# Shared activations and four score banks from head 32 on, one input transfer in another queue, small operations moved between engines, new orders

**Profiler page.** One profiled execution on the slowest core, in us unless ns is written; L12 is line 12 of the kernel. 1 busy time (PEld: TensorE's weight loads), 2 busy tenths in 40 slices (PEclk: granted clock), 3 DMA queues, 4 the chain that ended last, 5 costly groups with the idle time before them and its releaser, 6 DMA issues.

```text
span 92.6 us, 2924 instructions; the slowest of 8 cores (90.3 to 92.6 us)
## 1 busy us (share of the span) xinstructions
PE 79.4 (86%) x1153; PEld 52.1 (56%) x1153; DVE 66.7 (72%) x130; ACT 60.3 (65%) x126; POOL 42.9 (46%) x110
## 2 busy tenths in 40 slices
PE   5769999899898898789999999997999969988500
PEld 2058533434474566546777677665787747976300
DVE  4205865999899879088999999739641778797661
ACT  4501237454499677976897798697989948795400
POOL 7402780071860100120274446426248627999980
PEclk9999999999999999999999999999999999999965
DMA  1797399300000445100000000000000000000001
GB/s 27 135 228 239 48 149 123 40 7 0 2 0 2 65 71 82 28 5 0 0 9 0 11 2 0 7 2 1 7 1 7 2 27 0 0 7 0 0 28 57
DMA packets 4100, 3.28 MB, mean 35 GB/s; under 512 B 968, under 2 KB 3560, under 8 KB 4088
## 3 DMA queue, kind: packets, MB, share of 16 engines
q1 hardware_dynamic: 2936, 2.16, 11.1%
q0 software_dynamic: 880, 0.82, 7.5%
q10 hardware_dynamic: 272, 0.13, 0.5%
HBM read 3.04 MB, written 0.26 MB: 36 GB/s over the span
## 4 chain that ended last, share of the span: by engine, by line
PE 57%; DVE 14%; ACT 12%; issue 5%; POOL 5%; DMA 4%; POOLq 1%; SPq 0%; ACTq 0%
PE aux_ps L578 14%; DVE negmax L869 10%; PE exp_ps L560 9%; PE max_ps L533 6%; DMA xt<-in_x_t 4%; PE max_ps L388 4%; ACT probs L752 4%; ACT probs L799 4%; PE aux_ps L403 3%; PE max_ps L560 2%; ACT kq_op L696 2%; DVE scaled L965 1%; POOL rstd L1133 1%; PE aux_ps L501 1%; PE max_ps L427 1%
## 5 line engine op out<-in xcount | busy, mean ns | idle before, releaser
L869 DVE TENSOR_REDUCE negmax<-max_ps 128x2 f32<-128x1024 f32 x32 | 37.7, 1214 | 4.5 <-PE max_ps L533 4.5
L752 ACT ACTIVATE probs<-exp_ps 128x512 f32<-128x512 f32 x40 | 22.2, 594 | 5.0 <-PE exp_ps L560 4.6
L578 PE MATMUL aux_ps<-probs,v_op 128*32 128x128 f32 x512 | 17.3, 276 | 0.2 <-ACT probs L799 0.2
L560 PE MATMUL exp_ps<-kq_op 64*128 64x128 bf16 x208 | 14.9, 218 | 1.7 <-ACT probs L752 1.3
L578 PEld LDWEIGHTS aux_ps<-probs,v_op 128*32 128x32 f32 x512 | 13.0, 109 | 2.4 <-issue 0.4
L533 PE MATMUL max_ps<-kq_op 64*128 64x512 bf16 x64 | 13.7, 381 | 0.7 <-DVE negmax L869 0.2
L560 PEld LDWEIGHTS exp_ps<-kq_op 64*128 64x128 bf16 x208 | 9.5, 94 | 7.3 <-issue 3.3
L1062 POOL CAST negpart<-negmax 128x8 bf16<-128x8 f32 (+1 forms) x8 | 1.5, 189 | 12.7 <-DVE negmax L869 12.7
L799 ACT ACTIVATE probs<-exp_ps 128x1024 f32<-128x1024 f32 x6 | 6.1, 1022 | 0.9 <-issue 0.8
L533 PEld LDWEIGHTS max_ps<-kq_op 64*128 64x128 bf16 x64 | 4.1, 93 | 4.7 <-ACT kq_op L696 1.1
L799 ACT ACTIVATE probs<-max_ps 128x1024 f32<-128x1024 f32 x6 | 6.1, 1024 | 0.4 <-PE max_ps L560 0.4
(11 more groups left out here) (211 smaller groups left out, 170.1 us busy)
## 6 DMA issues: line engine op xcount, KB each, us to landing
kq_op<-parts_q SPq DMA_DIRECT2D x8, 64.0 KB, 2.5
post_sb<-in_post SPq DMA_DIRECT2D x1, 460.0 KB, 6.6
spread_sb<-in_spread SPq DMA_DIRECT2D x1, 320.0 KB, 5.7
xt<-in_x_t SPq DMA_DIRECT2D x2, 128.0 KB, 4.1
upm<-in_up_main POOLq DMA_DIRECT2D x1, 256.0 KB, 3.9
dnm<-in_down_main POOLq DMA_DIRECT2D x1, 256.0 KB, 5.6
out_y<-y_out SPq DMA_DIRECT2D x4, 64.0 KB, 1.6
wk_sb<-in_w_k ACTq DMA_DIRECT2D x1, 128.0 KB, 2.8
```

What stands on the lines that cost most here:

```text
L560: m = mm(BANK[exp_bank(e)][:, P * t:P * (t + 1)], kq_op[rows, j, P * t:P * (t + 1)], kq_op[rows, j, SEQ + P * c:SEQ + P * (c + 1)], start= ...
L578: m = mm(pv_ps[rows:rows + VCOLS, P * a:P * (a + 1)], v_op[:, t, 2 * pair_of(a, i) + w, :], probs[:, q % RING, j, P * t:P * (t + 1)], star ...
L752: nc.scalar.activation(probs[:, q % RING, e % 4, :], BANK[exp_bank(e)], ACT.Exp, scale=SCALE)\
L869: nc.vector.tensor_reduce(negmax[:, n, :], max_ps[:, 2 * (n % 2):2 * (n % 2) + 2, :], AX.X, ALU.max, negate=True).then_inc(max_taken, 1)
```

**Old kernel.**

- time, median of 3: 93.68 us (93.61 to 93.83)
- the profiled execution's own time: 94.45 us
- its span, slowest core (core 5): 92.6 us
- spans of the eight cores: 90.3 to 92.6 us
- TensorE busy: 79.4 us, 86%
- VectorE busy: 66.7 us, 72%
- ScalarE busy: 60.3 us, 65%
- GpSimd busy: 42.9 us, 46%
- chain that ended last, by engine: TensorE 57%, VectorE 14%, ScalarE 12%, issue 5%, GpSimd 5%, DMA 4%

**Task.**

```python
q = q * cos + rotate_half(q) * sin
k = k * cos + rotate_half(k) * sin
attn = softmax(einsum('bhsd,bhtd->bhst', q, k) * sqrt(8))
out = einsum('bhst,bhtd->bhsd', attn, v)          # then @ Wo.T
x = layernorm(x + out)
scores = sigmoid(x @ gate_w.T)                    # top 2 of scores + bias
routed = sum over the 2 experts: relu((x * s) @ up.T)**2 @ down.T
shared = relu(x @ shared_up.T)**2 @ shared_down.T
y = layernorm(x + routed + shared)
```

**Modification.** The exponentials go in pairs from number 32 on (before: 40), and from the same number on their scores rotate over four banks, `ex0`, `ex1`, `mx0`, `mx1`. The first half of the input goes through ScalarE's DMA queue and the key weights through SyncE's (before: the other way round). Which half of the experts' outputs ScalarE scales is now a table: chunk 0's first half and chunks 1, 2, 3's second halves (before: the second halves of chunks 2 and 3). One copy of centred rows (`cv.2`) and one division of heads (`ob.1`) are VectorE's, those of chunk 3 (`oa.3`, `ob.3`) GpSimd's, and several squares, relus, bias additions and gate steps change engine. One filler matmul is added ahead of the projections and some behind them go. The orders of all engines are new.

```diff
-WARM, WAITING, PLACING = 5, 0, (3, 2, 2, 1)
+WARM, WAITING, PLACING = 5, 1, (3, 2, 2, 0)
 PE_ORDER = """
-kz.3 ma.0 mb.0 kz.3 ma.1 mb.1 pl.0 qr.0 ma.2 mb.2 ma.3 mb.3 ko.0 kz.2 ma.4 mb.4
...
-pv.2 ex.14 ex.15 nt.4 ex.16 ex.17 pv.3 ex.18 ex.19 ma.16 mb.16 ma.17 mb.17 ex.20 ex.21 pv.4
-ex.22 ex.23 ma.18 mb.18 cc.0 ma.19 mb.19 ex.24 ex.25 ct.0 ma.20 mb.20 ex.26 u0.0 pv.5 nt.5
-ma.21 ex.27 ex.28 mb.21 ma.22 mb.22 u1.0 pv.6 ma.23 ex.29 ex.30 mb.23 ga.0 ma.24 ex.31 ex.32
-mb.24 ma.25 mb.25 pv.7 nt.6 ma.26 ex.33 ex.34 mb.26 ys.0 ex.35 ma.27 mb.27 ex.36 u2.0 ex.37
-pv.8 ex.38 ma.28 mb.28 ex.39 cc.1 ex.40 ex.41 ma.29 mb.29 ct.1 pv.9 nt.7 ex.42 ex.43 ex.44
-ex.45 ga.1 ma.30 mb.30 ma.31 mb.31 pv.10 nt.8 ex.46 ex.47 ex.48 ex.49 y0.0 ex.50 ex.51 pv.11
-nt.9 ex.52 ex.53 ex.54 ex.55 y1.0 pv.12 ex.56 ex.57 ex.58 ex.59 cc.2 pv.13 ex.60 ex.61 ex.62
-ex.63 ct.2 pv.14 u2.1 u2.2 pv.15 ga.2 u0.1 u0.2 ct.3 u1.1 cc.3 u1.2 y0.1 u1.3 ga.3
-y1.1 u0.3 y0.2 y1.2 ys.1 u2.3 ys.2 ys.3 y0.3 y1.3 su.3
+kz.3 ma.0 mb.0 ma.1 mb.1 kz.2 pl.0 qr.0 ma.2 mb.2 wc.0 ma.3 mb.3 ko.0 kz.2 ma.4
...
+pv.2 ex.14 ex.15 nt.4 ex.16 ma.16 mb.16 ma.17 mb.17 ex.17 pv.3 ex.18 ex.19 ma.18 mb.18 ex.20
+ma.19 mb.19 ex.21 ex.22 ma.20 mb.20 ex.23 pv.4 ex.24 ex.25 ma.21 mb.21 pv.5 nt.5 ex.26 ex.27
+ma.22 mb.22 cc.0 ma.23 mb.23 ex.28 ex.29 ct.0 ma.24 mb.24 ex.30 u0.0 pv.6 nt.6 ex.31 ma.25
+mb.25 ma.26 mb.26 ex.32 u2.0 ex.33 pv.7 u1.0 ma.27 mb.27 ex.34 ex.35 ex.36 ex.37 ga.0 ma.28
+mb.28 ma.29 mb.29 pv.8 nt.7 ex.38 ex.39 ex.40 ex.41 ys.0 ex.42 ex.43 pv.9 nt.8 ex.44 ex.45
+ma.30 mb.30 ma.31 mb.31 y0.0 pv.10 ex.46 ex.47 ex.48 ex.49 y1.0 ex.50 ex.51 pv.11 nt.9 ex.52
+ex.53 ex.54 ex.55 cc.1 pv.12 cc.2 ex.56 ex.57 ex.58 ex.59 u2.1 pv.13 ct.1 ex.60 ex.61 ex.62
+ex.63 ct.2 pv.14 ga.1 pv.15 ga.2 u2.2 u0.1 u0.2 ct.3 u1.1 cc.3 u1.2 y0.1 u1.3 ga.3
+y1.1 y0.2 y1.2 u0.3 ys.1 u2.3 ys.2 ys.3 y0.3 y1.3 su.3
 """
 ACT_ORDER = """
-qa.0 ke.1 ke.2 qa.1 ke.3 qa.2 qa.3 oe.0 oe.1 oe.2 nr.0 oe.3 nr.1 wt.0 qe.0 qe.1
...
-r0.1 cd.3 q0.2 r1.1 cb.3 q1.2 r1.3 sr.3 gx.3 r0.3 q0.3 s1.2 r2.3 q2.3 s1.3
+ke.1 qa.0 qa.1 ke.2 qa.2 ke.3 qa.3 wt.0 oe.0 oe.1 oe.2 nr.0 oe.3 nr.1 qe.0 qe.1
...
+sr.0 gx.0 nr.7 pp.38 pp.40 pp.42 nr.8 pp.44 s0.0 pp.46 pp.48 pp.50 nr.9 pp.52 cv.1 pp.54
+pp.56 pp.58 cd.1 pp.60 cd.2 pp.62 sr.1 gx.1 sr.2 gx.2 r0.1 r0.2 cd.3 r1.1 cb.3 r1.2
+q1.2 sr.3 gx.3 s1.1 r0.3 s1.2 r2.3 q0.3 q2.3 s1.3
 """
 DVE_ORDER = """
...
-rm.10 rm.11 rm.12 rm.13 rm.14 rm.15 t1.0 rc.0 rm.16 t2.0 rm.17 rm.18 rm.19 rm.20 va.0 rm.21
-rm.22 rm.23 rm.24 rm.25 si.0 t1.1 ba.0 tp.0 rc.1 ix.0 rm.26 t2.1 rm.27 pk.0 rm.28 rm.29
-va.1 rm.30 rm.31 si.1 s0.0 tp.1 ix.1 pk.1 t1.2 rc.2 ob.2 oa.2 s1.0 t2.2 b2.0 a2.0
-va.2 no.0 r2.2 q2.2 t1.3 rc.3 oa.3 ob.3 t2.3 si.2 r0.2 tp.2 ix.2 va.3 pk.2 r1.2
-ca.3 s0.1 q1.3 s1.1 gd.3 s0.2 si.3 ba.1 bi.3 tp.3 ba.2 ix.3 pk.3 pa.3 ba.3 ff.3
-b2.1 s0.3 a2.1 b2.2 a2.2 b2.3 no.1 a2.3 no.2 no.3
+rm.10 rm.11 rm.12 rm.13 rm.14 rm.15 rm.16 rm.17 rm.18 t1.0 rm.19 rc.0 rm.20 t2.0 rm.21 rm.22
+rm.23 rm.24 va.0 rm.25 rm.26 t1.1 rm.27 rc.1 rm.28 rm.29 ob.1 si.0 t2.1 ba.0 tp.0 ix.0
+pk.0 pa.0 ff.0 rm.30 rm.31 s1.0 t1.2 rc.2 ob.2 oa.2 t2.2 b2.0 a2.0 cv.2 no.0 r2.1
+va.1 va.2 t1.3 si.1 rc.3 bi.1 tp.1 r2.2 t2.3 si.2 ix.1 q0.1 pk.1 q2.2 va.3 q0.2
+ca.3 s0.1 r1.3 bi.2 q1.3 tp.2 ix.2 pk.2 si.3 bi.3 ff.2 tp.3 s0.2 ix.3 ba.1 pk.3
+ba.2 pa.3 ff.3 ba.3 s0.3 b2.1 a2.1 b2.2 a2.2 no.1 b2.3 a2.3 no.2 no.3
 """
...
-HALVED = (2, 3)
-
-LATE = 40
-
-PAIRED = 40
+SCALED = ((0, 0), (1, 1), (2, 1), (3, 1))
+
+LATE = 32
+
+PAIRED = 32
...
+def scaled_at(c, half):
+
+    return 4 if (c, half) in SCALED else 1
...
-            sp.dma_start(xt[:, COLS[0]], x_t[:, COLS[0]]).then_inc(xt_loaded, 16)
+            sp.dma_start(wk_sb[:, :, :], w_k.rearrange("j d o -> d j o")).then_inc(wk_loaded, 16)
...
-            def scale_outputs(c):
-                act.wait_ge(y_filled, 2 * c + 2)
+            def scale_outputs(c, half):
+                act.wait_ge(y_filled, 2 * c + half + 1)
                 act.wait_ge(factor_done[c], 1)
-                for e in range(4, 8):
-                    nc.scalar.activation(scaled[:, c, e, :], bank(c, "y1")[:, DIM * (e - 4):DIM * (e - 3)], ACT.Copy,
-                                         scale=factor[:, c, e:e + 1]).then_inc(y_scaled[1][c], 1)
+                for i in range(4):
+                    e = 4 * half + i
+                    nc.scalar.activation(scaled[:, c, e, :], bank(c, f"y{half}")[:, DIM * i:DIM * (i + 1)], ACT.Copy,
+                                         scale=factor[:, c, e:e + 1]).then_inc(y_scaled[half][c], 1)
...
-            act.dma_start(wk_sb[:, :, :], w_k.rearrange("j d o -> d j o")).then_inc(wk_loaded, 16)
+            act.dma_start(xt[:, COLS[0]], x_t[:, COLS[0]]).then_inc(xt_loaded, 16)
```

More of the change, by code:

```diff
@@ L58 @@
 COLS = (slice(0, 2 * P), slice(2 * P, HEAD_COLS))
-WARM, WAITING, PLACING = 5, 0, (3, 2, 2, 1)
+WARM, WAITING, PLACING = 5, 1, (3, 2, 2, 0)
 PE_ORDER = """
-kz.3 ma.0 mb.0 kz.3 ma.1 mb.1 pl.0 qr.0 ma.2 mb.2 ma.3 mb.3 ko.0 kz.2 ma.4 mb.4
-kz.1 qr.1 nt.0 ma.5 mb.5 kl.0 ma.6 mb.6 nt.1 wc.0 qp.0 ma.7 mb.7 ex.0 ex.1 ma.8
-mb.8 vp.0 ma.9 mb.9 ex.2 ex.3 nt.2 ma.10 mb.10 ex.4 ma.11 mb.11 ex.5 pv.0 ex.6 ex.7
-ma.12 mb.12 ma.13 mb.13 ex.8 nt.3 ex.9 pv.1 ex.10 ex.11 ma.14 mb.14 ma.15 mb.15 ex.12 ex.13
-pv.2 ex.14 ex.15 nt.4 ex.16 ex.17 pv.3 ex.18 ex.19 ma.16 mb.16 ma.17 mb.17 ex.20 ex.21 pv.4
@@ L74 @@
-ex.63 ct.2 pv.14 u2.1 u2.2 pv.15 ga.2 u0.1 u0.2 ct.3 u1.1 cc.3 u1.2 y0.1 u1.3 ga.3
-y1.1 u0.3 y0.2 y1.2 ys.1 u2.3 ys.2 ys.3 y0.3 y1.3 su.3
+kz.3 ma.0 mb.0 ma.1 mb.1 kz.2 pl.0 qr.0 ma.2 mb.2 wc.0 ma.3 mb.3 ko.0 kz.2 ma.4
+mb.4 kz.1 qr.1 nt.0 ma.5 mb.5 kl.0 ma.6 mb.6 nt.1 qp.0 ma.7 mb.7 ex.0 ex.1 vp.0
+ma.8 mb.8 ex.2 ex.3 ma.9 mb.9 nt.2 ma.10 mb.10 ex.4 ex.5 ma.11 mb.11 ex.6 pv.0 ex.7
+ma.12 mb.12 ex.8 ma.13 mb.13 ex.9 nt.3 pv.1 ex.10 ex.11 ma.14 mb.14 ma.15 mb.15 ex.12 ex.13
+pv.2 ex.14 ex.15 nt.4 ex.16 ma.16 mb.16 ma.17 mb.17 ex.17 pv.3 ex.18 ex.19 ma.18 mb.18 ex.20
@@ L76 @@
+ex.63 ct.2 pv.14 ga.1 pv.15 ga.2 u2.2 u0.1 u0.2 ct.3 u1.1 cc.3 u1.2 y0.1 u1.3 ga.3
+y1.1 y0.2 y1.2 u0.3 ys.1 u2.3 ys.2 ys.3 y0.3 y1.3 su.3
 """
 ACT_ORDER = """
-qa.0 ke.1 ke.2 qa.1 ke.3 qa.2 qa.3 oe.0 oe.1 oe.2 nr.0 oe.3 nr.1 wt.0 qe.0 qe.1
-qe.2 pr.0 pr.1 qe.3 vt.0 pr.2 nr.2 pr.3 pr.4 pr.5 pr.6 pr.7 pr.8 nr.3 pr.9 pr.10
-pr.11 pr.12 pr.13 pr.14 pr.15 pr.16 pr.17 nr.4 pr.18 pr.19 pr.20 pr.21 pr.22 pr.23 cv.0 pr.24
-cd.0 pr.25 r0.0 pr.26 nr.5 pr.27 pr.28 r1.0 pr.29 pr.30 sr.0 pr.31 pr.32 gx.0 nr.6 pr.33
@@ L82 @@
-pr.34 pr.35 pr.36 r2.0 pr.37 pr.38 pr.39 cv.1 pp.40 cd.1 nr.7 pp.42 pp.44 sr.1 gx.1 nr.8
-pp.46 pp.48 pp.50 nr.9 pp.52 pp.54 pp.56 pp.58 cv.2 pp.60 cd.2 pp.62 r2.1 q2.1 sr.2 gx.2
-r0.1 cd.3 q0.2 r1.1 cb.3 q1.2 r1.3 sr.3 gx.3 r0.3 q0.3 s1.2 r2.3 q2.3 s1.3
+ke.1 qa.0 qa.1 ke.2 qa.2 ke.3 qa.3 wt.0 oe.0 oe.1 oe.2 nr.0 oe.3 nr.1 qe.0 qe.1
+qe.2 pr.0 pr.1 qe.3 vt.0 pr.2 nr.2 pr.3 pr.4 pr.5 pr.6 pr.7 pr.8 pr.9 nr.3 pr.10
+pr.11 pr.12 pr.13 pr.14 pr.15 nr.4 pr.16 pr.17 pr.18 pr.19 pr.20 pr.21 pr.22 pr.23 pr.24 pr.25
@@ L85 @@
+nr.5 pr.26 pr.27 cv.0 pr.28 cd.0 pr.29 r0.0 pr.30 nr.6 pr.31 r2.0 pp.32 r1.0 pp.34 pp.36
+sr.0 gx.0 nr.7 pp.38 pp.40 pp.42 nr.8 pp.44 s0.0 pp.46 pp.48 pp.50 nr.9 pp.52 cv.1 pp.54
+pp.56 pp.58 cd.1 pp.60 cd.2 pp.62 sr.1 gx.1 sr.2 gx.2 r0.1 r0.2 cd.3 r1.1 cb.3 r1.2
+q1.2 sr.3 gx.3 s1.1 r0.3 s1.2 r2.3 q0.3 q2.3 s1.3
 """
 SP_ORDER = """
-nd.0 nd.1 nd.2 k1.0 k1.1 k1.2 k1.3 k1.4 k1.5 nd.3 k1.6 k1.7 nd.4 nd.5 nd.6 nd.7
+nd.0 nd.1 nd.2 k1.0 k1.1 k1.2 k1.3 k1.4 k1.5 k1.6 k1.7 nd.3 nd.4 nd.5 nd.6 nd.7
 nd.8 nd.9 st.0 st.1 st.2 st.3
@@ L91 @@
 rm.0 rm.1 qm.0 hi.0 rm.2 rm.3 lo.0 hi.1 rm.4 lo.1 qm.1 rm.5 rm.6 rm.7 rm.8 rm.9
-rm.10 rm.11 rm.12 rm.13 rm.14 rm.15 t1.0 rc.0 rm.16 t2.0 rm.17 rm.18 rm.19 rm.20 va.0 rm.21
-rm.22 rm.23 rm.24 rm.25 si.0 t1.1 ba.0 tp.0 rc.1 ix.0 rm.26 t2.1 rm.27 pk.0 rm.28 rm.29
-va.1 rm.30 rm.31 si.1 s0.0 tp.1 ix.1 pk.1 t1.2 rc.2 ob.2 oa.2 s1.0 t2.2 b2.0 a2.0
-va.2 no.0 r2.2 q2.2 t1.3 rc.3 oa.3 ob.3 t2.3 si.2 r0.2 tp.2 ix.2 va.3 pk.2 r1.2
-ca.3 s0.1 q1.3 s1.1 gd.3 s0.2 si.3 ba.1 bi.3 tp.3 ba.2 ix.3 pk.3 pa.3 ba.3 ff.3
-b2.1 s0.3 a2.1 b2.2 a2.2 b2.3 no.1 a2.3 no.2 no.3
+rm.10 rm.11 rm.12 rm.13 rm.14 rm.15 rm.16 rm.17 rm.18 t1.0 rm.19 rc.0 rm.20 t2.0 rm.21 rm.22
[4 more added lines that the diff above has]
+ba.2 pa.3 ff.3 ba.3 s0.3 b2.1 a2.1 b2.2 a2.2 no.1 b2.3 a2.3 no.2 no.3
 """
 POOL_ORDER = """
[L100 to L105, removed]
+ic.0 ng.0 xa.0 xp.0 xb.0 xq.0 xc.0 xa.1 xp.1 xb.1 xq.1 xs.0 hi.2 xs.1 lo.2 xc.1
+hi.3 lo.3 hi.4 lo.4 hi.5 ob.0 lo.5 oa.0 cb.0 hi.6 lo.6 q0.0 pw.0 e1.0 q2.0 q1.0
+hi.7 oa.1 lo.7 sq.0 gd.0 hi.8 lo.8 s2.0 bi.0 sf.0 hi.9 lo.9 z4.0 z2.0 z1.0 z0.0
+cb.1 v2.0 p2.0 cb.2 q2.1 pw.1 e1.1 e1.2 pw.2 sq.1 gd.1 s2.1 oa.3 ob.3 sf.1 gd.2
+sq.2 s2.2 sf.2 pa.1 ff.1 q1.1 pw.3 e1.3 sq.3 gd.3 pa.2 s2.3 z4.1 sf.3 z2.1 z4.2
+z1.1 z2.2 z0.1 z1.2 z0.2 v2.1 p2.1 v2.2 p2.2 v2.3 p2.3
 """
@@ L288, in build_layer @@
         ct_taken, ct_cast = each("ct_taken"), each("ct_cast")
-        c_taken = sem("c_taken")
+        c_taken, sh_taken = sem("c_taken"), sem("sh_taken")
```

(28 more changed lines are left out.)

**Forecast.** It took no one engine to hold the kernel throughout, with VectorE's row maxima carrying the waits from 40 to 50 us. Its terms summed as 93.68 - 1.2 - 0.3 + 0.8 = 93.0 us, range 91.9 to 94.2.

**After the run.** Change in run time: -1.5%.

The changed kernel took 92.36 us (92.14 to 92.52, 4 runs), the kernel before beside it 93.75 us; ratio 0.9852, 95% interval 0.9824 to 0.9880: 1.39 us faster. Times and ratios in this document are those of the executions in the fast state; counts of starts take the others too, but for one that ran at a granted clock down to 0.85.

What follows compares the result with a forecast made beforehand.

Steps and rivals of the forecast that it cites:

- VectorE's idle time filled earlier: From 30 to 40 us: of 3.8 idle us of VectorE, one row maximum or more can be used earlier, gaining 1.2 us.
- three or four pairs of scores before exponential 26: Attention stage: the new order fills three or four more score pairs before exponential 26 or so; part of the 1.2 us.
- the variance leave the stretch: Attention stage: the 0.95 us variance between VectorE's row maxima was to leave the stretch; part of the 1.2 us.
- Pairs from head 32 on: ScalarE's exponentials: eight singles made four pairs save 0.66 us; with four scaled copies of chunk 0 in return, 0.3 us counted.
- a clause without a number: Score banks from head 32: four banks let TensorE run further ahead; no size of its own.
- Chunk 1's work comes back in the tail: Tail: chunk 1's deferred centring, gate and shared activation cost nearly full length on busy VectorE and GpSimd; 0.8 us lost.
- The start, nothing gained: Start: equal-sized transfers change queues but the projection needs both, so nothing gained; fewer filler matmuls worth 0.1 us at most.
- The rival named in the prediction: Tail: two chunks' feed-forward at once lengthens it 2 us against 1.5 won, ending at 94.2 us; slower overall had 0.31.

**Why the prediction was right in sign and short in size.**

The prediction was 93.0 us with a range from 91.9 to 94.2; measured were 92.36. The direction and the range held, and the gain was 1.39 us instead of 0.7. That the sum came so near is in part luck: the terms had other sizes and another cause than the prediction gave them. By the marks in the traces the new orders alone cost 0.4 us, the added banks gave 1.4, and about 0.5 us, by subtraction, lie in the start, where nothing was expected.

The main cause of the measured outcome, and of the 0.9 us that every core gains: the four score banks from head 32 on, together with orders that make the row maxima in time for them. With the changed kernel's banks set back to two (and single exponentials up to 39) the time between the first and the last value product was 44.7 us; with four banks it was 43.4, and 44.3 in the kernel before. Where the value products stand, in us after the first of them, on one core of each kernel:

| kernel | 8th | 10th | 12th | 16th (last) |
|---|---|---|---|---|
| before | 21.60 | 28.64 | 35.19 | 43.50 |
| changed | 20.66 | 27.87 | 33.43 | 42.57 |
| changed, two banks, singles up to 39 | 20.66 | 29.44 | 34.79 | 43.93 |
| changed, four banks, singles up to 39 | 20.65 | 27.80 | 33.38 | 42.51 |
| before, pairs and four banks from 32 | 21.61 | 31.88 | 38.48 | 46.79 |

(The orders place the value products at somewhat different points of the other work; the last one has nearly the same work ahead of it in all five.)

Point by point:

- **VectorE's idle time filled earlier, 1.2 us gained.** VectorE was indeed busy 8.10 us between 30 and 40 us instead of 6.21, and the eighth value product came 0.94 us sooner, though some of chunk 0's feed-forward work then still lay behind it. But this alone does not shorten the kernel: with two banks it was all used up by the tenth value product (29.44 us against 28.64), and at the end the new orders stood 0.4 us behind the old. As a gain of its own this term fell; what the earlier row maxima buy is that two of their banks can be lent to the exponentials: with the old orders the same loan, with pairs, left TensorE waiting 1.9 us for a row maximum and 1.2 us for a pair of exponentials. The lead was also smaller than the prediction read from the orders (three or four pairs of scores before exponential 26): one pair more stands ahead of exponential 26, at most three ahead of 28 and of 32. And it had the variance leave the stretch, which it did not: it still stands between row maxima, 0.95 us of the chain. It is chunk 0's, and the new order has it behind row maximum 24; only chunk 1's has moved behind the last one.
- **Pairs from head 32 on, 0.66 us of ScalarE's time, 0.3 us net.** The step that failed: the prediction read the gain from the activation's length and gave the banks a clause without a number. With four banks and single exponentials up to 39 the time between the marks was 43.3 to 43.4 us, the same as with pairs. The price was too high as well: 594 ns is the length of one single exponential, but two in a row took 1.08 us because they overlap, so four pairs save 4 x 0.06 = 0.24 us. The banks took away TensorE's waits of 0.67 and 0.77 us for exponentials to empty a bank, together about the 1.4 us; all its waits for single exponentials fell from 2.3 to 0.8 us.
- **Chunk 1's work comes back in the tail, 0.8 us lost.** Wrong in place. From the last value product to the end it is 18.4 to 18.5 us in both kernels. A loss of about this size came earlier: 1.76 us ahead at the twelfth value product, the changed kernel is 0.93 ahead at the sixteenth, after chunk 1's centring and gate matmuls that the old order had done by the twelfth. That these matmuls are the cause is read from the orders; no run moved them alone. The tail did not lengthen, although VectorE and GpSimd looked full in it: the share of busy time did not give the price. Whether it had room, or the work that changed engines made up for what came in, was not separated.
- **The start, nothing gained.** Not settled. Of the 1.39 us, 0.9 lie behind the first value product on every core; the other 0.5 us of that comparison, by subtraction, lie in the start of the slowest core. Late starts (29 us or later) were 73 of 368 with the old start and 19 of 216 with the new one, over all executions whose cores' spans are on record and allow the subtraction; but the changed kernel with two banks, which has the new start, had 7 of 32, and with the new start alone the time was 0.9976 of the kernel before (0.9925 to 1.0026). Run a second time, the change measured 0.9886 (0.9820 to 0.9951), which 0.9 us alone (0.9904) would explain. A gain of the start of up to half a microsecond is possible; it was not shown. What the traces do show is what goes with a late start: in nine of the 80 profiled cores of all kernels the eight key projections took 3.6 us or more, and these are nine of the twelve cores whose value products began at 29.0 us or later. Eight of the nine had the old start (of 24 cores), one the new one (of 40).

The rival named in the prediction, the tail lengthened by 2 us under two chunks at once, did not come: the tail's length did not change, 18.4 to 18.5 us.

The Trainium skill, "PSUM — Partial Sum Buffer", section "Summary: rules for kernel authors", says to let engines read a different bank than the one matmuls write, and to guard by bank with semaphores. This kernel does that, and the waits of 0.67 and 0.77 us are what the guard costs when two banks are too few.

**What to carry to other kernels.**

When a producer and a consumer alternate over two buffers and one of them also runs other work in between, look for waits on the buffer before pricing the operations: four buffers were worth 1.4 us where a consumer 6% shorter (1.02 instead of 1.08 us) was worth nothing. Borrow buffers only from a stage that the order has already brought ahead; lent in the old orders, with pairs, the same banks cost 3.3 us. And take the time of a series of pipelined instructions from the timeline, not from the length of one times their number.

**What the runs showed of the hardware.**

TensorE ran at two paces at the start while the profile's granted clock read 1.00 throughout. The key projections (least, median and longest ns, start of first and last), core 0 of the kernel before and core 7:

```profile
L388 PE MATMUL max_ps<-xt,wk_sb x8: 624/634/767, 5.4 to 8.5; 128*128 128x256 f32 x8
```

```profile
L388 PE MATMUL max_ps<-xt,wk_sb x8: 379/379/469, 4.4 to 6.0; 128*128 128x256 f32 x8
```

On core 0 the same eight matmuls took 3.74 us in a row, after TensorE had waited 1.27 us for the input; on core 7 of the same run they took 1.98 us, about half. The timeline of core 0, and its granted clock (the figure behind GpSimd's busy time) in the same stretch:

```profile
3.51 0.63 PE L380 MATMUL aux_ps<-tab_sb 128*128 128x512 bf16 x1
5.42 3.74 PE L388 MATMUL max_ps<-xt,wk_sb 128*128 128x256 f32 x8 [1.27 <-DMA xt<-in_x_t]
```

```profile
5.00:7.00 2.00, 1.58 (x4) 1.34 (x5) 0.00 (x0) 0.00 (x0) 0.00 (x0) 1.00 1.09 196
7.00:9.00 2.00, 2.00 (x7) 1.55 (x6) 1.12 (x2) 0.23 (x1) 0.00 (x0) 1.00 0.78 263
```

A granted clock of 1.00 is the level of 2.4 GHz, so the record and the pace disagree here by a factor of about two. The Trainium skill, "TensorE: Matmul & The Clock Gate", Part 1, states that the array runs at half rate until activity has released it, and that the recorded clock events have been seen to be unreliable. The pace in this trace agrees with both. The wait alone does not bring the slow pace: after waits of 1.03 us (core 1 of the kernel before with one filler) and 0.95 us (core 6 of the kernel before with pairs and four banks) the eight took 1.97 us, and core 2 of the kernel before took 3.13 us with no wait ahead of them. What does bring it stays open.

TensorE's clock could also fall in the middle of the kernel. In the kernel before with pairs and four banks from head 32 on, TensorE waited 1.92 us for a row maximum near 52 us on every core. On core 4 it was busy 0.80 of the 2 us from 52 to 54 us, and in the next 2 us its granted clock was 0.50, the level of 1.2 GHz; the ninth value product fell there and took 1.93 us instead of 1.08. On core 2 it was busy 0.38 of the same 2 us, and the clock stayed at 1.00. This is what parts the three cores with 48.8 to 48.9 us between the marks from the five with 47.6.

Not expected either: behind the first value product all eight cores agreed to 0.1 us in nine of the ten profiles, all but this last one, so that what varies between cores and executions lies ahead of it: by subtraction the first value product began at 26.8 to 31.0 us in 36 executions of the kernel before.
